# Expert-weight remainders moved into earlier passes, the TensorE expert program unrolled, masked queries split over two engines

## What was changed

1. The expert weights' second chunk is split into a tensor of its own, `last_r` (the arena's second half); the remainder of the first chunk goes in place into `w_gu_r`. VectorE's remainders (`wide_rest`, `last_parts`) and ScalarE's copies, all after the passes before, now stand at named places inside the last two passes, but for `last_parts` of three experts. Each `last_parts` now covers only partitions 64 to 127.
2. TensorE's expert loop of 19 turns with two tiles each is written out as 38 tiles; the register with the next tile's expert number is loaded one tile ahead.
3. Of the two masked query chunks of window attention, the second is made by ScalarE (six activations with a scale by the head's mask), on a semaphore of its own.
4. The transposed scores of full attention run four heads (four 32-row strips) in turn instead of two, after taking all four banks.

```diff
-        wide_hi, wide_lo = (arena[:, k * N_GATE:(k + 1) * N_GATE]...)
+        wide_hi, last_r = (arena[:, k * N_GATE:(k + 1) * N_GATE]...)
...
+                def queries_0():          # ScalarE
+                    act.wait_ge(filled["q"], ps_.use("q", "q", HEAD) + 1)
+                    act.wait_ge(s_qblk[0], ps_.batch[HEAD] + 1)
+                    for h in range(HC):
+                        st = nc.scalar.activation(q_blk[0][0:CP, 1, h, :], ps["q"][0:CP, HW:2 * HW], ACT.Copy,
+                                                  scale=head_mask[:, h:h + 1])
+                    st.then_inc(s_qblk[1], 1)
+                    act.wait_ge(s_qblk[1], ps_.batch[HEAD] + 1)
+                    act.sem_inc(freed["q"], 1)
...
                     nc.scalar.activation(in_hi[:], ps["m"][:]..., ACT.Copy).then_inc(s_in_hi, 1)
+                if HEAD in on:
+                    queries_0()
                 if HEAD in on and not ps_.opening:
                     group_normed((ps_.batch[HEAD] + 1) % B)
-                if on == [2]:
+                if 1 in on and 0 not in on:
                     act.wait_ge(s_wf, 16 * 2 * E)
                     rounded(E - LATE, E)
+                    for e in range(E):
+                        nc.scalar.activation(last_r[:, e], w_gu[:, e, 1], ACT.Copy).then_inc(s_last_hi, 1)
             passes(act, run)
-            for e in range(E):
-                act.wait_ge(s_wide_lo, e + 1)
-                nc.scalar.activation(w_gu_r[:, e, 0], w_gu[:, e, 1], ACT.Copy).then_inc(s_last_hi, 1)
...
                 def scores_t_1(first, last):
-                    for j0 in range(first, last, 2):
-                        both = (j0, j0 + 1)
-                        for j in both:
-                            r = RING_BANK[("st", j, 1)]
-                            take(r, ("st", j), 1)
-                        for t in range(BT):
-                            for k, part in enumerate((k_hi, k_lo)):
-                                for j in both:
...
+                    four = range(first, last)
+                    for j in four:
+                        take(RING_BANK[("st", j, 1)], ("st", j), 1)
+                    for t in range(BT):
+                        for k, part in enumerate((k_hi, k_lo)):
+                            for j in four:
...
-                        pe.wait_ge(s_qblk[0], KC * batch[0] + c + 1)
+                        pe.wait_ge(s_qblk[c], batch[0] + 1)
...
             e = expert(0)
             gate_or_up(0, 0, e, 0)
             rows_t(1, 1, 1)
             gate_or_up(0, 0, e, 1)
-            with pe.Fori(0, NT // 2) as i:
-                before = None
-                for j, s in ((2 * i + 1, 1), (2 * i + 2, 0)):
-                    e = expert(j)
-                    gate_or_up(j, s, e, 0)
-                    hidden_t(j - 1, 1 - s)
-                    rows_t(j + 1, 1 - s, i + 2)
-                    gate_or_up(j, s, e, 1)
-                    if before is None:
-                        before = expert(j - 1)
-                    down(j - 1, 1 - s, before)
-                    before = e
+            next_e = expert(1)
+            before = e
+            for j in range(1, NT):
+                s, e = j % 2, next_e
+                gate_or_up(j, s, e, 0)
+                hidden_t(j - 1, 1 - s)
+                rows_t(j + 1, 1 - s, (j + 1) // 2 + 1)
+                gate_or_up(j, s, e, 1)
+                if j + 1 < NT:
+                    next_e = expert(j + 1)
+                down(j - 1, 1 - s, before)
+                before = e
...
+            def wide_rest(first, last):       # VectorE
+                for e in range(first, last):
+                    dve.wait_ge(s_wide_hi, e + 1)
+                    nc.vector.tensor_tensor(w_gu_r[:, e, 0], w_gu[:, e, 0], wide_hi[:, e], ALU.subtract).then_inc(s_last, 1)
+            def last_parts(first, last):
+                for e in range(first, last):
+                    dve.wait_ge(s_last_hi, e + 1)
+                    nc.vector.tensor_tensor(last_r[CR:P, e], w_gu[CR:P, e, 1], last_r[CR:P, e],
+                                            ALU.subtract).then_inc(s_last, 1)
+            MIXED = 5
...
+                if on == [2]:                 # ahead of residual(1)
+                    wide_rest(E - 1, E)
+                    last_parts(0, 1)
...
                     layer_norm(1, batch[2])
+                if on == [2]:
+                    last_parts(1, MIXED)
...
                     st.then_inc(s_topb[1], 1)
+                if 1 in on and 0 not in on:
+                    wide_rest(0, E - LATE)
...
-                    queries_0(0)
-                    queries_0(1)
+                    queries_0()
...
+                if 1 in on and 0 not in on:
+                    wide_rest(E - LATE, E - 1)
                 if 1 in on:
                     normalised(1)
...
-            wide_rest(0)
-            wide_rest(1)
-            for e in range(2, E):
-                wide_rest(e)
-                last_parts(e - 2)
-            last_parts(E - 2)
-            last_parts(E - 1)
+            last_parts(MIXED, E)
             dve.wait_ge(s_meta_ps, 4)
```

More of the change, by code:

```diff
@@ L198, in program @@
         arena = sb("arena", [P, 2 * N_GATE], F32R)
-        wide_hi, wide_lo = (arena[:, k * N_GATE:(k + 1) * N_GATE].rearrange("p (e n) -> p e n", e=E) for k in range(2))
+        wide_hi, last_r = (arena[:, k * N_GATE:(k + 1) * N_GATE].rearrange("p (e n) -> p e n", e=E) for k in range(2))
         used = [0]
@@ L349, in program @@
         s_wide_hi = sem("s_wide_hi")
-        s_wide_lo = sem("s_wide_lo")
         s_last_hi = sem("s_last_hi")
@@ L373, in program @@
         s_in0 = sem("s_in0")
-        s_qblk = [sem("s_qblk0")]
+        s_qblk = [sem(f"s_qblk0{c}") for c in range(KC)]
         s_in_hi = sem("s_in_hi")
@@ new lines, in scores_t_1 @@
+                    four = range(first, last)
+                    assert last - first == STRIPS
+                    for j in four:
[3 more added lines that the diff above has]
+                            for j in four:
+                                g, rows = strip(j)
+                                nc.tensor.matmul(ps[RING_BANK[("st", j, 1)]][:, t * HW:(t + 1) * HW],
+                                                 part[rows, g, t * P:(t + 1) * P], q_part[rows, g, :],
+                                                 start=(k == 0), stop=False, skip_group_check=True)
+                        for j in four:
+                            g, rows = strip(j)
+                            r = RING_BANK[("st", j, 1)]
+                            mm = nc.tensor.matmul(ps[r][:, t * HW:(t + 1) * HW],
+                                                  ident_b[rows, rows.start + g:rows.start + g + 1].to_broadcast([32, P]),
+                                                  shift[1][rows, :], start=False, stop=True, skip_group_check=True)
+                            if t == BT - 1:
+                                mm.then_inc(filled[r], 1)
@@ L1192, in gate_or_up @@
                             for k, x, w in ((0, tile_lo, wide_hi[:, bass.ds(e, 1)]), (0, tile_hi, wide_hi[:, bass.ds(e, 1)]),
-                                            (0, tile_hi, wide_lo[:, bass.ds(e, 1)]), (1, tile_hi, w_gu_r[:, bass.ds(e, 1), 1]),
-                                            (1, tile_lo, w_gu_r[:, bass.ds(e, 1), 1]))]
+                                            (0, tile_hi, w_gu_r[:, bass.ds(e, 1), 0]), (1, tile_hi, last_r[:, bass.ds(e, 1)]),
+                                            (1, tile_lo, last_r[:, bass.ds(e, 1)]))]
                 for n, (k, x, w) in enumerate(products):
@@ L1217, in _ @@
             pe.wait_ge(s_wf, 16 * 2 * E)
-            pe.wait_ge(s_last, E)
+            pe.wait_ge(s_last, 2 * E)
             rows_t(0, 0, 1)
@@ L1223, in _ @@
             gate_or_up(0, 0, e, 1)
-            with pe.Fori(0, NT // 2) as i:
-                before = None
-                for j, s in ((2 * i + 1, 1), (2 * i + 2, 0)):
-                    e = expert(j)
-                    gate_or_up(j, s, e, 0)
-                    hidden_t(j - 1, 1 - s)
-                    rows_t(j + 1, 1 - s, i + 2)
-                    gate_or_up(j, s, e, 1)
-                    if before is None:
-                        before = expert(j - 1)
-                    down(j - 1, 1 - s, before)
-                    before = e
+            next_e = expert(1)
[10 more added lines that the diff above has]
+                before = e
             hidden_t(NT - 1, 0)
-            down(NT - 1, 0, expert(NT - 1))
+            down(NT - 1, 0, before)
         @block.vector
@@ L1482, in maxima_1, with queries_0 @@
                                                 AX.X, ALU.max).then_inc(freed[r], 1)
[L1484 to L1489, removed]
+                def queries_0():
+                    wait_filled("q", "q", HEAD)
+                    q = ps["q"][0:CP, 0:HW]
```

(4 more changed lines are left out.)

## What the kernel has to compute

```python
x = x + window_attn(gn(x))          # 12 heads, 8x8 windows, relative position bias
t = tokens(x)
t = t + attn(ln(t))                 # 12 heads of 16, 256 tokens per image
n = ln(t)
probs, idx = top_k(softmax(n @ gate_w.T), 2);  probs /= probs.sum()
# per token and chosen expert e: 192 -> 384 -> 192
y_e = (silu(n @ gate_bank[e]) * (n @ up_bank[e])) @ down_bank[e]
t = t + sum(probs * y_e)
```

## The kernel as it stood

| what | value |
|---|---|
| median of 3 runs | 551.24 us (550.81 to 551.95) |
| the profiled execution: time, span | 552.63 us, 550.8 us |
| mean granted TensorE clock | 0.903 |
| TensorE (PE) busy | 455.9 us (83%) |
| VectorE (DVE) busy | 354.1 us (64%) |
| ScalarE (ACT) busy | 185.7 us (34%) |
| GpSimd (POOL) busy | 188.3 us (34%) |
| masked queries, L1489 DVE | 16 times, mean 1731 ns |
| exponentials of full attention, L572 ACT | 96 times, mean 602 ns |
| transposed scores, L941 PE | 384 times, 33.1 us busy |
| adding expert rows, L765 POOL | 39 times, mean 1579 ns |

### Profiler output for the unedited kernel

One profiled execution on the slowest core, in us unless ns is written; L12 is line 12 of the kernel. 1 busy time (PEld: TensorE's weight loads), 2 busy tenths in 40 slices (PEclk: granted clock), 3 DMA queues, 4 the chain that ended last, 5 costly groups with the idle time before them and its releaser, 6 DMA issues.

```text
span 550.8 us, 13823 instructions
## 1 busy us (share of the span) xinstructions
PE 455.9 (83%) x4739; PEld 361.7 (66%) x4740; DVE 354.1 (64%) x958; ACT 185.7 (34%) x392; POOL 188.3 (34%) x158
## 2 busy tenths in 40 slices
PE   4977999999999999999998977300599999999990
PEld 2845767677677766777766654300588898888880
DVE  6676686888887888888886644383245544554450
ACT  3332244262352532624425152231122333233320
POOL 5541000013040120220401202084366776676742
PEclk9998899999999999999997756555699999999995
DMA  7961000100000001000011300100133334333431
GB/s 187 374 250 72 1 1 2 36 3 15 19 0 14 19 0 33 0 15 19 0 36 52 137 19 3 33 1 10 39 60 58 61 65 67 57 61 65 67 48 15
DMA packets 20126, 27.73 MB, mean 50 GB/s; under 512 B 5594, under 2 KB 16314, under 8 KB 19970
## 3 DMA queue, kind: packets, MB, share of 16 engines
q0 software_dynamic: 8560, 9.12, 10.2%
q1 hardware_dynamic: 11106, 15.89, 8.8%
q10 hardware_dynamic: 432, 2.36, 1.1%
HBM read 19.46 MB, written 7.90 MB: 50 GB/s over the span
## 4 chain that ended last, share of the span: by engine, by line
PE 65%; DVE 14%; ACT 5%; issue 5%; DMA 4%; POOL 3%; ACTq 0%; SPq 0%; POOLq 0%; DVEq 0%
PE bank L1196 10%; PE bank L866 6%; PE bank L853 6%; PE bank L1041 5%; PE bank L959 4%; PE bank L941 4%; PE bank L926 3%; PE bank L1019 3%; PE bank L1212 3%; DVE top L1481 3%; POOL lists L742 3%; PE bank L895 3%; PE bank L1205 2%; ACT soft L572 2%; DMA out<-soft 2%
## 5 line engine op out<-in xcount | busy, mean ns | idle before, releaser
L724 POOL TENSOR_TENSOR ln_rstd<-ln_var,half 128x2 f32<-128x2 f32 x16 | 11.3, 709 | 199.3 <-DVE ln_var L1397 191.0
L765 POOL DMA_INDIRECT out<-soft x39 | 61.6, 1579 | 37.0 <-SPq L496 17.0
L1481 DVE TENSOR_REDUCE top<-bank 128x2 f32<-128x512 f32 x96 | 61.0, 684 | 14.8 <-PE bank L926 14.7
L742 POOL DMA_INDIRECT lists<-entry,place_u x32 | 45.6, 1426 | 61.3 <-DVE place_u L1471 54.0
L1634 DVE TENSOR_TENSOR tile_lo<-bank,tile_hi 128x256 fp32r<-128x256 f32 x40 | 17.0, 425 | 74.1 <-ACT tile_hi L661 74.1
L572 ACT ACTIVATE soft<-bank 128x512 f32<-128x512 f32 x96 | 49.6, 602 | 26.7 <-PE bank L947 26.6
L671 ACT ACTIVATE soft<-bank 128x384 f32<-128x384 f32 x39 | 19.2, 492 | 96.7 <-PE bank L1205 96.7
L758 POOL DMA_INDIRECT soft<-rows,soft x40 | 39.4, 984 | 26.6 <-issue 11.0
L1212 PE MATMUL bank<-w_d,soft 128*128 x234 | 44.6, 327 | 0.7 <-ACT soft L671 0.7
L1196 PE MATMUL bank<-arena,tile_hi 128*128 x156 | 40.8, 343 | 0.0
L1212 PEld LDWEIGHTS bank<-w_d,soft 128*128 128x128 f32 x234 | 39.3, 189 | 1.2 <-issue 1.2
(11 more groups left out here) (190 smaller groups left out, 984.8 us busy)
## 6 DMA issues: line engine op xcount, KB each, us to landing
w_gu<-in_w_gu SPq DMA_DIRECT2D x5, 768.0 KB
w_d<-in_w_d SPq DMA_DIRECT2D x8, 288.0 KB
w_gu<-in_w_gu ACTq DMA_DIRECT2D x3, 768.0 KB
xt<-in_xt SPq DMA_DIRECT2D x1, 1536.0 KB, 13.8
out<-xt SPq DMA_DIRECT2D x8, 192.0 KB
rows<-normed SPq DMA_DIRECT2D x8, 192.0 KB, 2.0
w_gu<-in_xc SPq DMA_DIRECT2D x1, 1344.0 KB, 11.0
w_d<-in_w SPq DMA_DIRECT2D x1, 960.0 KB, 14.9
```

Source lines behind the costliest of these rows:

```text
L742: nc.gpsimd.indirect_dma_start(list_dram, bass.IndirectOffsetOnAxis(ap=place_u[:, t, k:k + 1], axis=0), entry[:, t, k, :], None).then_inc( ...
L765: nc.gpsimd.indirect_dma_start(out, bass.IndirectOffsetOnAxis(ap=row_u[:, j:j + 1], axis=0), y[:, j % 2, :], None, compute_op=ALU.add).the ...
L1481: nc.vector.tensor_reduce(top[1][:, :, j], ps[r][:].rearrange("p (t m) -> p t m", t=BT), AX.X, ALU.max).then_inc(freed[r], 1)
```

## On the chip

The edit saved 2.7% of the run time.

The changed kernel takes 537.54 us (median of 4 runs, 533.88 to 539.55) against 551.6 us for the kernel before in the same comparison: a ratio of 0.9732, 95% interval 0.967 to 0.9794. The profiled execution of it took 533.88 us, span 532.1 us, mean granted clock 0.909; the spans of the other three runs were 534.6 to 537.7 us at 0.897 to 0.905.

A forecast was written before the change was run, and what follows sets the result against it. The prediction saw a different bound per stage: GpSimd's send held by VectorE before the experts, TensorE in the expert stage, mixed effects in the passes. It summed 551.2 - 11.6 - 6 - 2 = 531.6 us, predicting 531.5, range 524 to 539.

The forecast's parts named there:

- The sends behind the last pass: Between last pass and experts: GpSimd's third indirect send ends about 365.3 us instead of 376.9, taking 11.6 us off the path.
- held back until the last remainder, hence shorter with fewer of them: GpSimd's 15.12 us third send waits for VectorE's sixteen remainders; with three left, 2.86 us, it ends 0.83 us after them.
- the remainders cost nothing where they went: Last two passes: the remainders moved ahead land where VectorE waits for TensorE, so nothing is charged.
- The expert stage: TensorE's nearly gapless expert tiles: writing out the loop gains 8.0 us at most, taken as 6 us.
- the loop's turn: TensorE's expert loop: the tile crossing the turn takes 3.86 us against 3.44; 0.42 us goes 19 times, 8.0 us at most.
- GpSimd as the next limit: Expert stage: GpSimd's idle time has 16.2 us waiting for earlier rows to be added, only 10.1 us for VectorE's results.
- The passes: Attention passes: denser scores and less VectorE work against bunched exponentials and more ScalarE work; 2 us gain, sign left open.
- VectorE's relief: In the passes: VectorE loses one 1.73 us operation a pass, while ScalarE gets six more operations.
- The scores of full attention with four heads in turn: In the passes: four-strip scores may run denser, but four exponentials come in one bunch and all four banks must be free.

## Review

### Why the time fell as forecast, and which steps of the forecast failed

The forecast was 531.5 us with a range of 524 to 539; measured were 537.54 us. The direction and the range held. Of the three terms one was right in size with a reason only half right, one was too small, one had the wrong sign; that the sum came out near is in part luck, as the last two misses cancel.

**The sends behind the last pass: 11.6 us forecast, 11.4 us measured, the reason only half right.** The main cause of the gain is that GpSimd's third send of the last lists takes 1.72 us instead of 15.12 us. The forecast read it as held by VectorE for as long as VectorE's sixteen remainders ran, and so paid for by the remainders that the change moves away. That VectorE holds it is borne out: the 15.12 us end 0.83 us after the last remainder, and the short sends end 0.82 to 0.84 us after the end of one. But the length of the work isn't what counts: in the changed kernel the send got in at the end of the first of the three remainders left beside it, with the other two still to run. With all sixteen remainders put back behind the passes of the changed kernel the sends took 1.60 and 1.66 us, and the kernel 539.58 us. The kernel before, with nothing moved and one more wait ahead of the first remainder, on a semaphore that had been satisfied since the program's start, took 544.7 us against 554.76 us, its send 1.60 us. A small operation added there instead, which made the remainders start later, left the send at 15.17 us.

So some 9 us of these 11.4 us need no move (from VectorE's copy of the token counts behind the last pass to the first expert tile: 31.82 us before, 22.95 us in the changed kernel with all remainders put back); moving the remainders is worth the other 2.5 us (20.43 us). The step that failed is "held back until the last remainder, hence shorter with fewer of them". That the size fits is luck: the send lost 13.4 us and not 11.6 us, and 1.9 us came back, as the last send and the landing of the lists took 7.70 us where they took 5.79 us. That the remainders cost nothing where they went is borne out: with them moved, and the queries left on VectorE, the passes behind the opening took 272.70 us, 272.57 us before.

The Trainium skill, page "SBUF — State Buffer", section "SBUF: two separate sides", tells of a port pair that VectorE and GpSimd share, also where a VectorE operation has two inputs in SBUF and GpSimd's operation reads SBUF: the one that starts first holds it "for the whole instruction; the other fully blocks". Taken alone, that would let a send in at the end of the operation that runs. The trace agrees for the short sends, which get in at the first end of a remainder, and doesn't for the 15.12 us, through which fifteen such ends went by. What opens the first of them stays open, for the added wait and for the changed kernel, which has none: there a gap of 0.03 us stands ahead of the first remainder, where the kernel before lets it start 0.07 us ahead of the end of the operation before it, but no run tests the gap by itself, and none shows what the two engines ask for at that moment.

**The expert stage: 6 us forecast, 9.5 us measured.** The forecast took the loop's turn for the whole cost, 0.42 us every second tile and 8.0 us at most, and took off 2 us for GpSimd as the next limit. The step that failed is the first: the loop cost more than its turn. Written out, the tile inside a turn got faster too, from 3.44 to 3.27 us. With the loop put back the tiles were at 3.43 and 3.83 us, the stage at 160.0 us, and the kernel took 549.15 us. With the program written out, but the expert's number loaded at the head of its tile, the kernel took 539.24 us, the same within the intervals: the early load gives nothing that can be told. The loop cost (3.43 + 3.83) / 2 - 3.27 = 0.36 us a tile, 14 us over 39 tiles, of which 9.5 us were realised. The rest shows mainly as a few tiles of 3.5 to 4.5 us. That GpSimd is the next limit is borne out in part: in the longest of these tiles TensorE waited 1.06 us for gathered rows, and from about 485 us on the chain that ended last runs through GpSimd's sends; what lengthens the other tiles no row shows.

The Trainium skill, page "Advanced Engine Details and Errata", section "Control Flow Timing", puts a branch at about 51 ns and a compare-and-branch at about 108 ns. The trace differs: in the kernel with the loop put back, the compare-and-branch at the turn takes 0.21 us in TensorE's instruction queue. The turn's 0.40 us over the tile beside it is more still, and the tile inside the turn, which has no branch, paid 0.16 us as well. Behind the branch (at 443.60 us) the queue loads the expert's number, 0.30 us, and works on registers until the next tile's first product starts at 444.93 us. The profile puts the 0.30 us for which TensorE idles there down to VectorE, but both results for which that product waits were ready by 443.82 us.

**The passes: a gain of 2 us forecast, a loss of 2.2 us measured in the profile (+4.9 in the opening, -2.7 in the rest).** The forecast weighed the masked queries, of which the change gives ScalarE one half, by the steady pass and never looked at the opening, where ScalarE was at work on its rounding copies; that is the step that failed. There its six activations end at 30.97 us, TensorE waits 3.43 us for them, and a pass later 1.79 us. Behind the first of these waits the granted clock falls: 0.62 between 35 and 40 us, so for most of that stretch the 1.2 GHz level, where the kernel before had 1.00, the 2.4 GHz level. The wait set the scores 2.46 us back (31.02 against 28.56 us), and the first weighted values of window attention, behind the fall of the clock, came 3.63 us later than before (43.33 against 39.70 us). With the queries put back on VectorE the first weighted values of full attention came at 86.51 instead of 91.03 us, the clock from 30 to 40 us was 1.00 again, and the kernel took 533.85 us instead of 537.54 us (ratios to the kernel before of 0.9624 and 0.9732). The lost opening may also be why the median lies above the profiled run; that run alone has a trace, but in three other kernels with the same opening the granted clock from 30 to 40 us was 0.50 to 0.53, and the first weighted values of full attention came at 95.3 to 96.8 us.

In the steady passes little came of either edit, as the forecast guessed. VectorE's relief is worth 36.19 - 35.79 = 0.4 us a pass. The scores of full attention with four heads in turn run denser (24 products, from the first to the operation behind them, from 258.96 to 259.89 us, 0.93 us, where two heads in turn took 255.44 to 256.71, 1.27 us), three times a pass. But with them and the queries on VectorE a pass takes 36.19 us, as before with 36.18: of the 1.0 us saved a pass, two waits took back 0.6 us. TensorE's wait for ScalarE's copy of the values grew from 0.68 to 1.03 us, and a new wait of 0.27 us for the exponentials came ahead of the second group. Where the other 0.4 us went was not traced.

**What made up the sum.** In the profiles +4.9 - 2.7 - 11.4 - 9.5 = -18.7 us; in the medians 537.54 - 551.6 = -14.1 us: the changed kernel's profiled run is the fastest of its four, and a slower opening in the others would fit the difference, but they have no trace. Against the forecast the expert stage gave 3.5 us more and the passes 4.2 us less.

### What to carry to other kernels

When a row of one engine ends with the last of another's operations, test whether its length follows the amount of that work before paying for moving it: here one more wait in the kernel before bought most of what moving thirteen of sixteen operations seemed to buy. Work given to an engine with idle time is weighed at every place where it runs, the opening too, and by what stands ahead of it in that engine's order; the delay from a TensorE wait there can grow where the granted clock falls behind it (2.46 us became 3.63 us here). A short loop on the engine that bounds a stage is worth writing out by the whole tile, not by the branch alone.

### What the runs showed of the hardware that was not expected

- An indirect send of GpSimd beside sixteen VectorE operations in a row takes 15.12 to 15.17 us or 1.60 to 1.73 us, and in the kernel before one more semaphore wait ahead of the first of them, though long satisfied, decides which.
- A semaphore count placed behind GpSimd's sends rises before the sends are through: it rose at 359.41 us, and VectorE passed the wait on it by 360.71 us, while the third of the four sends began at 360.88 us.
- In a TensorE loop of two tiles, the tile without the turn too is 0.16 us longer (3.43 against 3.27 us) than written out; the compare-and-branch of a turn takes 0.21 us in TensorE's queue, the last one, which leaves the loop, 0.08 us.
- Four 32-row strips in turn take 0.93 us for 24 products where two strips take 1.27 us: the gain is a quarter, not half, and the steady pass got no shorter by it (36.19 against 36.18 us).
